# A depthwise convolution moved from VectorE and ScalarE taps into four accumulating matmuls

## What was changed

The tap weights are multiplied into the x projection's weights once (`w_taps`, four 128x128 matrices), and the convolution becomes four projections of `h`, shifted by one token each, that accumulate in one PSUM bank. The three zero columns of padding move from `xpad` to `h_ch`; `xpad` and its copy go. ScalarE reads the bank once, with the convolution's bias. In the loop, taps 0 and 1 stand where the x projection stood (step 3), taps 2 and 3 in step 4, and the dt projection, which uses the same bank, waits for the read-out. In the prologue the dt projection comes first, and the four taps replace the x projection and two filler matmuls.

```diff
-        h_ch = sb("h_ch", [128, B * L])
+        h_ch = sb("h_ch", [128, B * XP])
-        xpad = sb("xpad", [128, B * XP])
+        cw_rows = sb("cw_rows", [128, KW, D]); w_taps = sb("w_taps", [128, KW, D])
...
+        def h_cols(b):
+            return bass.ds(b * XP + KW - 1, L)
...
+            eng.dma_start(cw_rows[:, :, :].rearrange("p k d -> p (k d)"), w_conv.to_broadcast([128, KW * D])).then_inc(
+                S["cw_in"], 16)
             eng.dma_start(ws[:, :, :], w_s).then_inc(S["ws_in"], 16)
...
-            def conv(n, k):
-                src = xpad[:, bass.ds(n * XP + k, L)]
-                dve.wait_ge(S[("cv_a", "cv_b", "cv_c")[k - 1]], n + 1)
-                if k == 3 and not isfirst(n):
-                    dve.wait_ge(S["xc_rdy"], n)
-                a, b = (cv0, cv1) if k % 2 else (cv1, cv0)
-                inc(dve.scalar_tensor_tensor(b[:, :], src, v(V_CW + k), a[:, :], ALU.mult, ALU.add),
-                    ("cv_b", "cv_c", "cv_rdy")[k - 1])
...
                     if after:
-                        if g == 5:
-                            conv(n, 1)
                         if g == 6:
-                            conv(n, 3)
                             biased_scores(n)
...
                     if after:
-                        if g == 5:
-                            conv(n, 2)
                         if g == 6:
                             less_max(n)
...
             inc(last, "xh_tok_rdy")
+            dve.wait_ge(S["win_in"], 16)
+            dve.wait_ge(S["cw_in"], 16)
+            inc(dve.tensor_tensor(w_taps[:, :, :], win[:, W_X:W_X + D].unsqueeze(1).to_broadcast([128, KW, D]),
+                                  cw_rows[:, :, :], ALU.mult), "taps_rdy")
...
             ln_stats(1)
-            conv(0, 1)
-            conv(0, 2)
-            conv(0, 3)
...
-            def x_out(n):
+            def conv_out(n):
                 act.wait_ge(S["pe_x"], n + 1)
-                act.wait_ge(S["set_dve"], 1)
-                go("xpad_rdy", xpad[:, bass.ds(n * XP + KW - 1, L)], bank(n, u_ps[0])[:, :], ACT.Copy)
-
-            def conv_0(n):
-                act.wait_ge(S["xpad_rdy"], n + 1)
                 if not isfirst(n):
-                    act.wait_ge(S["cv_c"], n)
-                go("cv_a", cv0[:, :], xpad[:, bass.ds(n * XP, L)], ACT.Identity, scale=v(V_CW), bias=v(V_CB))
+                    act.wait_ge(S["xc_rdy"], n)
+                go("cv_rdy", cv[:, :], bank(n, u_ps[0])[:, :], ACT.Identity, bias=v(V_CB))
...
-                        if g == 3:
-                            x_out(n)
-                            conv_0(n)
                         if g == 4:
+                            conv_out(n)
                             softplus_sides(n)
...
-            x_out(0)
-            conv_0(0)
             softplus_sides(0)
             softplus_exp(0)
             softplus_log(0)
+            conv_out(0)
             conv_sigmoid(0, 0)
...
+            def conv_taps(n, taps, after, first=work):
+
+                after()
+                if isfirst(n):
+                    pe.wait_ge(S["taps_rdy"], 1)
+                for k in taps:
+                    mm = pe.matmul(bank(n, first)[:, :], w_taps[:, k, :], h_ch[:, bass.ds(n * XP + k, L)],
+                                   start=(k == 0), stop=(k == KW - 1))
+                if KW - 1 in taps:
+                    mm.then_inc(S["pe_x"], 1)
...
                     if after and g == 3:
-                        project(n, W_X, last("h_ch_rdy", n + 1), "pe_x")
+                        conv_taps(n, (0, 1), last("h_ch_rdy", n + 1))
+                    if after and g == 4:
+                        conv_taps(n, (2, 3), nothing)
                     if before and g == 4:
                         gn_mean(b - 1)
                     if after and g == 4:
-                        project(n, W_DT, last("xpad_rdy", n + 1), "pe_dt")
+                        project(n, W_DT, last("cv_rdy", n + 1), "pe_dt")
...
-            project(0, W_X, last("h_ch_rdy", 1), "pe_x", u_ps[0])
-            project(0, W_DT, nothing, "pe_dt", da_ps)
-            keep_clock(2)
+            project(0, W_DT, last("h_ch_rdy", 1), "pe_dt", da_ps)
+            conv_taps(0, range(KW), nothing, u_ps[0])
             scores(0, last("xn_ch_rdy", 1))
```

More of the change, by code:

```diff
@@ L53, with mamba_moe @@
     [0, KW, 1, 1, 1, 1, 1, 1, 2, NG, E]).tolist()
-def mamba_moe(nc, x, xT, const, vec, w_in, w_out, w_r, w_s, b_r, out, dt_moved, u_moved):
+def mamba_moe(nc, x, xT, const, vec, w_in, w_conv, w_out, w_r, w_s, b_r, out, dt_moved, u_moved):
     with ExitStack() as ctx:
@@ L131, in mamba_moe @@
         dtr = sb("dtr", [128, L]); ur = sb("ur", [128, L])
-        cv0 = sb("cv0", [128, L]); cv1 = sb("cv1", [128, L])
+        cv = sb("cv", [128, L])
         sx_t = sb("sx_t", [128, L]); zl = sb("zl", [128, L]); sz_t = sb("sz_t", [128, L]); sg_t = sb("sg_t", [128, L])
@@ L166, in mamba_moe @@
         names = """
-        cst_in vec_in win_in wout_in wr_in ws_in br_in x0_in x_in xch_in
+        cst_in vec_in win_in cw_in taps_rdy wout_in wr_in ws_in br_in x0_in x_in xch_in
         set_dve set_act set_pool consts_ready
@@ L172, in mamba_moe @@
         pe_gparts g_parts_rdy br_hi br_mid br_lo br_left
-        pe_dt sp_pos sp_abs sp_exp sp_ln dtv_rdy pe_x xpad_rdy cv_a cv_b cv_c cv_rdy sx_e sx_l sx_rdy xc_rdy uv_rdy
+        pe_dt sp_pos sp_abs sp_exp sp_ln dtv_rdy pe_x cv_rdy sx_e sx_l sx_rdy xc_rdy uv_rdy
         dt_hi dt_res dt_mid dt_lo u_hi u_res u_mid u_lo dt_parts_out u_parts_out dt_parts_rdy u_parts_rdy
@@ L281, in _ @@
             dve.memset(top2[:, :, :], -1.0)
-            inc(dve.memset(xpad[:, :].rearrange("p (b t) -> p b t", b=B)[:, :, 0:KW - 1], 0.0), "set_dve")
+            inc(dve.memset(h_ch[:, :].rearrange("p (b t) -> p b t", b=B)[:, :, 0:KW - 1], 0.0), "set_dve")
             def ln_stats(n):
@@ L591, in _ @@
             dve.wait_ge(S["sx_rdy"], 1)
-            inc(dve.tensor_tensor(xc[:, 0:L], cv1[:, :], sx_t[:, :], ALU.mult), "xc_rdy")
+            inc(dve.tensor_tensor(xc[:, 0:L], cv[:, :], sx_t[:, :], ALU.mult), "xc_rdy")
             exp_sum(0)
@@ L690, in h_out @@
                 act.wait_ge(S["pe_h"], n + 1)
-                go("h_ch_rdy", h_ch[:, cols(n)], bank(n, g_ps)[:, :], ACT.Identity, scale=v(V_LG), bias=v(V_LB))
+                go("h_ch_rdy", h_ch[:, h_cols(n)], bank(n, g_ps)[:, :], ACT.Identity, scale=v(V_LG), bias=v(V_LB))
             def softplus_sides(n):
@@ L730, in conv_sigmoid @@
                         act.wait_ge(S["xc_rdy"], n)
-                sigmoid(part, n, ("sx_e", "sx_l", "sx_rdy"), sx_t[:, :], cv1[:, :] if part == 0 else sx_t[:, :])
+                sigmoid(part, n, ("sx_e", "sx_l", "sx_rdy"), sx_t[:, :], cv[:, :] if part == 0 else sx_t[:, :])
             def zl_out(n):
@@ L948, in x_silu @@
                 wait_apart(pool, ("sx_rdy", n + 1), ("cv_rdy", n + 1))
-                tt("xc_rdy", xc[:, slot(n)], cv1[:, :], sx_t[:, :], ALU.mult)
+                tt("xc_rdy", xc[:, slot(n)], cv[:, :], sx_t[:, :], ALU.mult)
             def x_dt(n):
@@ L1032, in project @@
                 after()
-                pe.matmul(bank(n, first)[:, :], win[:, w:w + D], h_ch[:, cols(n)], start=True, stop=True).then_inc(
+                pe.matmul(bank(n, first)[:, :], win[:, w:w + D], h_ch[:, h_cols(n)], start=True, stop=True).then_inc(
                     S[done], 1)
+            def conv_taps(n, taps, after, first=work):
[7 more added lines that the diff above has]
+                    mm.then_inc(S["pe_x"], 1)
             def last(name, count):
@@ L1164, in out_res @@
                     pe.wait_ge(S["wout_in"], 16)
-                pe.matmul(work[:, :], wout[:, O_RES:O_RES + D], h_ch[:, cols(b)], start=True, stop=False)
+                pe.matmul(work[:, :], wout[:, O_RES:O_RES + D], h_ch[:, h_cols(b)], start=True, stop=False)
             def out_s(b):
@@ L1274, in _ @@
             for ps, half in zip(LAST_BANKS, HALVES):
-                pe.matmul(ps[:, half], wout[:, O_RES:O_RES + D], h_ch[:, b * L:][:, half], start=True, stop=False)
+                pe.matmul(ps[:, half], wout[:, O_RES:O_RES + D], h_ch[:, b * XP + KW - 1:][:, half], start=True, stop=False)
             gn_spread(b)
@@ L1330 @@
     arrays = {
-        "x": x, "xT": x.reshape(B * L, D).T, "const": const, "vec": vec, "w_in": w_in, "w_out": w_out,
+        "x": x, "xT": x.reshape(B * L, D).T, "const": const, "vec": vec, "w_in": w_in,
+        "w_conv": a["L0_attn_conv_w"][:, 0, :].T.reshape(1, KW * D), "w_out": w_out,
         "w_r": a["L0_ffn_Wr"].transpose(2, 0, 1), "w_s": a["L0_ffn_Ws"].transpose(2, 0, 1),
```

## The program it belongs to

```python
h = _layer_norm(u, ln_g, ln_b)
proj = jnp.einsum('bld,od->blo', h, in_proj_w)
x = proj[..., 0 * DM:1 * DM]
z = proj[..., 1 * DM:2 * DM]
dt_raw = proj[..., 2 * DM:3 * DM]
...
xc = jax.lax.conv_general_dilated(x.transpose(0, 2, 1), conv_w, window_strides=(1,),
        padding=[(KW - 1, 0)], feature_group_count=DM, dimension_numbers=('NCH', 'OIH', 'NCH'))
xc = jax.nn.silu(xc + conv_b[None, :, None]).transpose(0, 2, 1)
dt = jax.nn.softplus(dt_raw)
...
hstate = dA * hstate + dt_t[..., None] * B_t[:, None, :] * x_t[..., None]
y_t = jnp.sum(hstate * C_t[:, None, :], axis=-1)
...
# the experts, on the same normalized tokens; its SiLU gates the Mamba output
xe = jnp.einsum('bsd,eod->bseo', u, Wr) + br
x = x + s * g
```

## Baseline

| what | before |
|---|---|
| time, median of 3 runs | 274.08 us |
| span of the profiled execution | 271.7 us |
| TensorE matmul (PE) busy | 227.7 us, 84% |
| TensorE weight load (PEld) busy | 77.4 us, 28% |
| VectorE (DVE) busy | 239.8 us, 88% |
| ScalarE (ACT) busy | 130.1 us, 48% |
| GpSimd (POOL) busy | 138.5 us, 51% |
| the 12 convolution taps on VectorE (L375) | 13.4 us, 1116 ns each |
| the 64 scans on VectorE (L397) | 91.4 us, 1427 ns each |
| the projections (L1033), 26 matmul records | 13.6 us, 606 ns each |

### Profiler output for the unedited kernel

One profiled execution on the slowest core, in us unless ns is written; L12 is line 12 of the kernel. 1 busy time (PEld: TensorE's weight loads), 2 busy tenths in 40 slices (PEclk: granted clock), 3 DMA queues, 4 the chain that ended last, 5 costly groups with the idle time before them and its releaser, 6 DMA issues.

```text
span 271.7 us, 3457 instructions
## 1 busy us (share of the span) xinstructions
PE 227.7 (84%) x819; PEld 77.4 (28%) x821; DVE 239.8 (88%) x431; ACT 130.1 (48%) x239; POOL 138.5 (51%) x105
## 2 busy tenths in 40 slices
PE   7899969994799999669859999687969986999581
PEld 2532224420222234213212344122222232222130
DVE  3798735999999999999995999999988899999765
ACT  3885443873433778753322788554223354322040
POOL 1020312499633546876375456875484465356532
PEclk9997557997579999979997999797997999999898
DMA  6926420001741000002641000004621000000101
GB/s 184 377 52 77 138 78 1 0 19 35 93 136 29 0 1 5 19 16 47 94 133 39 0 0 0 19 19 64 119 87 42 0 0 0 0 2 0 40 0 39
DMA packets 11438, 13.62 MB, mean 50 GB/s; under 512 B 752, under 2 KB 9632, under 8 KB 11168
## 3 DMA queue, kind: packets, MB, share of 16 engines
q1 hardware_dynamic: 11424, 13.47, 20.3%
HBM read 7.17 MB, written 4.19 MB: 42 GB/s over the span
## 4 chain that ended last, share of the span: by engine, by line
PE 30%; DVE 28%; issue 16%; DMA 13%; SPq 9%; ACT 3%; DVEq 1%; ACTq 0%
PE f_ps L1111 9%; DMA u_moved<-u 8%; DVE hs L397 7%; SPq L232 7%; DVE dbu L389 4%; DMA u_parts<-u_moved 4%; PE y_ps L1146 3%; PE u_ps L1073 3%; PE g_ps L1105 3%; PE da_ps L1073 2%; PE s_ps L1132 2%; DVE cv L375 2%; DVE xg L410 2%; DVE dt L380 2%; SPq L243 2%
## 5 line engine op out<-in xcount | busy, mean ns | idle before, releaser
L920 POOL TENSOR_TENSOR hc<-hs,c_row 128x512 f32<-128x512 f32 x63 | 83.9, 1332 | 95.9 <-DVE hs L397 57.5
L397 DVE TENSOR_TENSOR_SCAN hs<-da,dbu 128x512 f32<-128x512 f32 x64 | 91.4, 1427 | 0.3 <-PE y_ps L1146 0.3
L642 ACT ACTIVATE da<-da_ps,a_neg 128x512 f32<-128x512 f32 x64 | 43.7, 683 | 80.4 <-PE da_ps L1073 75.5
L1111 PE MATMUL f_ps<-xg,wr 128*128 128x512 f32 x128 | 74.9, 670 | 0.0
L410 DVE TENSOR_TENSOR xg<-g_ps,xn_ch 128x512 f32<-128x512 f32 x64 | 42.9, 671 | 11.0 <-PE g_ps L1105 11.0
L389 DVE TENSOR_TENSOR dbu<-u_ps,b_row 128x512 f32<-128x512 f32 x64 | 43.4, 679 | 6.2 <-PE u_ps L1073 4.7
L1105 PE MATMUL g_ps<-g_parts,sel_ex 48*128 48x512 bf16 (+1 forms) x64 | 26.0, 407 | 22.4 <-DVE xg L410 22.2
L1073 PE MATMUL u_ps<-u_parts,sel_ch 96*128 (+1 forms) x60 | 25.0, 417 | 7.4 <-DMA u_parts<-u_moved 7.3
L1111 PEld LDWEIGHTS f_ps<-xg,wr 128*128 128x128 f32 x128 | 26.2, 212 | 15.2 <-issue 6.6
L1105 PEld LDWEIGHTS g_ps<-g_parts,sel_ex 48*128 48x128 bf16 x64 | 6.0, 93 | 68.2 <-issue 67.8
L1073 PE MATMUL da_ps<-dt_parts,sel_ch 96*128 (+1 forms) x60 | 24.8, 413 | 0.0
(11 more groups left out here) (178 smaller groups left out, 296.8 us busy)
## 6 DMA issues: line engine op xcount, KB each, us to landing
dt_moved<-dt SPq DMA_DIRECT2D x12, 128.0 KB
u_moved<-u SPq DMA_DIRECT2D x12, 128.0 KB
dt_parts<-dt_moved SPq DMA_DIRECT2D x4, 384.0 KB, 6.6
u_parts<-u_moved SPq DMA_DIRECT2D x4, 384.0 KB, 3.3
x_tok<-in_x SPq DMA_DIRECT2D x4, 256.0 KB, 4.5
wr<-in_w_r SPq DMA_DIRECT2D x1, 1024.0 KB, 7.6
x_ch<-in_xT SPq DMA_DIRECT2D x1, 1024.0 KB, 8.6
b_row<-bc_rows SPq DMA_DIRECT2D x4, 256.0 KB, 5.2
```

The source lines that it names most:

```text
L397: inc(dve.tensor_tensor_scan(hs[:, g % RING, :], da[:, g % DRING, :], dbu[:, g % 2, :], 0.0, ALU.mult, ALU.add), "scan_done")
L642: act.activation(dst, src, func, **kw).then_inc(S[name], 1)
L920: pool.tensor_tensor(dst, a, b, op).then_inc(S[name], 1)
L1111: mm = pe.matmul(f_ps[:, :], wr[:, e, :], xg[:, e % 2, :], start=False, stop=(e == E - 1))
```

## On the chip

New time over old: 1.0239, so slower.

The changed kernel takes 280.78 us (median of 4 runs, 279.89 to 281.44), against 274.1 us for the kernel before (median of its 4 runs on the same chip): a ratio of 1.0239, 95% interval [1.0193, 1.0285]. It is slower by about 6.6 us (5.3 to 7.8 by the interval). The profiled execution has a span of 278.8 us, against 271.7.

The account below looks back on a forecast made before the run. TensorE was taken to set the pace in steps 3 to 5. Terms +7.8, +2.5, -2.0, about -1.0 and about +0.3 summed to +7.6 us on 274.1, giving 281.5 us, range 277 to 285.

Parts of the forecast that it names:

- Three more projections, +7.8: Steps 3 to 5, loop: three more projections like x's 0.87 us per prepared batch, 2.6 us in three batches, +7.8 us.
- The dt projection must wait for the read-out of the shared bank: Loop, behind the last tap: 1.1 us wait on ScalarE, about 0.4 hidden by group-norm matmul from batch 1 on, +2.5 us.
- VectorE's relief: Loop: three taps per batch leave VectorE, only the third on the chain in batches 1 and 2, -2.0 us; collisions about -1.0.
- The collisions: Loop: with the taps off VectorE, fewer collisions with GpSimd, about -1.0 us, an estimate.
- The prologue, +0.3: Prologue: three VectorE taps (2.33 us) and two ScalarE operations give way to four matmuls and one read-out, about +0.3 us.
- The strongest way to the other side: Loop: engines may alternate as limit; all VectorE tap time leaves the path, near 271 us; faster by over 1%: chance 0.04.

## Review

### Why the prediction was right

The forecast was 281.5 us, slower than before (274.1 us and a sum of +7.6); the kernel takes 280.78 us.

**The main cause.** Per prepared batch the change adds three fp32 projections of 512 tokens, 0.86 us each, in steps 3 and 4, where TensorE is already busy without a gap. With three of the four taps left out of the loop and all else as changed, steps 3 to 9 of the three scanned batches beside which another is prepared became 7.9 us shorter, and the ratio to the kernel before fell from 1.0239 to 1.0006. That is 6.4 us, the loss.

**The account.** Starting from the kernel before, steps 3 to 9 of the three batches changed by -3.5 us when VectorE's loop taps were left out; by +2.7 when the one-tap matmul form with its exposed wait stood in their place; and by +7.9 when the other three taps were added. The sum is +7.1 us, the whole change of these stretches. The loss in the times is 6.6 us, with an interval from 5.3 to 7.8.

**"Three more projections, +7.8."** Measured +7.9. The step was sound: in the stretches that they were put into, TensorE had no idle time (14.0 of 14.0 and 13.0 of 13.0 us), and each projection showed in full. One detail was wrong, with little effect on the sum: the prediction put the granted clock at 1.00 in both stretches, and it was 0.86 on average in batch 0's.

**"The dt projection must wait for the read-out of the shared bank, 1.1 us in batch 0 and 0.7 later, +2.5."** Measured 1.06, 0.80 and 0.83, together 2.7, as the difference between the kernel with one tap as a matmul and the kernel before with only ScalarE's tap. The wait is plain in batch 1 of the changed kernel (timeline: start us, us, engine, line, operation, out<-in, count, idle before it and what ended it):

```profile
108.67 1.88 PE L1025 MATMUL work<-h_ch,w_taps 128*128 x4
110.38 0.28 PE L1147 MATMUL y_ps<-gmv,cst 128*128 128x2 f32 x2
110.58 0.69 ACT L633 ACTIVATE cv<-work,vecs 128x512 f32<-128x512 f32 x1 [1.89 <-PE work L1025]
110.93 1.23 DVE L393 TENSOR_TENSOR_SCAN hs<-da,dbu 128x512 f32<-128x512 f32 x1
111.32 1.12 PE L1016 MATMUL work<-h_ch,win 128*128 x2 [0.66 <-ACT cv L633]
112.38 0.39 PE L1099 MATMUL g_ps<-g_parts,sel_ex 48*128 x1
```

From one spread of the gate to the next (`g_ps`, 107.04 to 112.38) it takes 5.34 us, where the kernel before needed 2.80 (101.63 to 104.43): 1.72 us for two taps, and 0.8 for the wait. The Trainium skill, in "Perfetto Trace Analysis", section "Matmuls", advises that independent groups of matmuls rotate through different PSUM banks, so that one is read out while the next runs; this trace agrees, with 0.66 us of TensorE idle before a projection that shares the bank, and the kernel has given all of its eight PSUM tiles a use already.

**"VectorE's relief gives -2.0 by the third tap and -1.0 by fewer collisions, and nothing in batch 0."** Measured -3.5 in all, 0.47 of it in batch 0. The total was 0.5 us too small, and it was near by luck, since its parts came out otherwise. Leaving out VectorE's taps from the kernel before made batch 1 shorter by 0.60 us from `xg` (VectorE's multiply by the gate) of step 4 to that of step 5, where the first tap stood, and by 1.52 in the next step, where the second and third stood (1.80 and 1.09 us, 2.9 together); the step after that became 0.59 us longer. Of the 11.1 us of tap time that VectorE had in the loop (13.4 less 2.3 in the prologue), only 3.5 came back.

**The collisions.** The prediction had fewer of them; they moved to other instructions. With the first tap (1.56 us in batch 1) gone, the scan behind it met GpSimd's multiply and took 2.10 us instead of 1.21. The 0.59 us come mainly from the group norm's last one-column operation, which took 1.18 us beside a GpSimd multiply, and 0.16 us after its end in the kernel before. In batch 1 of the changed kernel a scan that ran beside GpSimd's multiplies took 2.20 us, and the one before it, while GpSimd stood idle, 1.23 (the same timeline, step 6):

```profile
116.45 1.26 POOL L903 TENSOR_TENSOR hc<-hs,c_row 128x512 f32<-128x512 f32 x1
116.59 2.20 DVE L393 TENSOR_TENSOR_SCAN hs<-da,dbu 128x512 f32<-128x512 f32 x1
...
117.72 2.13 POOL L903 TENSOR_TENSOR zs<-zl,sz_t 128x512 f32 x1
```

Taking an instruction from VectorE leaves GpSimd's work where it is, and it meets the next one. The Trainium skill, in "GPSIMD Engine Reference", section "1. Specifications", lists GpSimd's SBUF interfaces as shared with VectorE, with contention for VectorE instructions that have two SBUF inputs. The trace agrees: the scan and the one-column operations have two inputs in SBUF, and `xg`, which reads one of its two from PSUM, stayed between 0.65 and 0.69 us in all 64 steps of every kernel that was run.

**"The prologue, +0.3."** At a granted clock of 1.00 from 8.5 to 12 us, the changed prologue fetched batch 0's parts at 35.56 and 35.69 us in two executions and the old one between 34.51 and 35.35 us in four, so up to there it costs between 0.2 and 1.2 us. In the profiled execution of the changed kernel it was 36.50, at a granted clock of 0.51. In the times the prologue can't be told from zero: with the old one put back, the ratio was 1.0199 against 1.0239, and the intervals overlap.

**"The strongest way to the other side: the engines take turns as the limit, and VectorE's relief pays for the matmuls, 271 us."** It did not come true for the change as made. It was not empty, though. With the dt projection moved ahead of the taps, all matmuls kept, batches 1 and 2 took 26.38 us from step 3 to step 9 against 26.36 before, and the whole kernel 1.0066 times the time of before. Batch 0 still paid 3.4 us; about 1 us of that is work at the lower clock, an estimate from the 2.1 us that it lasted there, and the rest would fit with VectorE's room in batch 0 (0.47 us of relief). The same exchange in the kernel before, without the matmul form, brought nothing (1.006). So the prediction held for this placement, and more than half of the loss lies in the order of the two projections: 3.6 us in steps 3 to 9, 4.7 of 6.6 us by the ratios. In each of batches 1 and 2 it is 0.8 us of exposed wait and 1.0 us in which VectorE met GpSimd's multiplies less; the second part is read from the traces and not shown by a run of its own.

### What to carry to other kernels

Work moved from VectorE to TensorE is priced by the stretch that receives it, not by the busy shares of the whole: at 84% and 88% overall, one engine had no gap in steps 3 to 5 while the other's relief gave back 3.5 of 11.1 us. Here the two engines took turns as the limit, and what each change cost didn't add up: the same nine matmuls cost 5.2 us beside VectorE's taps and 7.9 us without them, so price a removal and an addition together. When a result must leave a shared PSUM bank before the next matmul, choose the order so that other matmuls cover the read-out; here exchanging the two groups gave back 3.6 us in steps 3 to 9, 4.7 by the ratios. Work taken from VectorE while GpSimd is busy brings less than its duration, since the next instruction may meet the same GpSimd multiply: even an operation on one value per channel took 1.08 us there instead of 0.16.

### What the runs showed of the hardware that I had not expected

The granted clock of TensorE differs between executions in stretches with the same work: in the prologue, from 8.5 to 12 us, it was 0.51 in one execution of the new prologue, which is almost all at the lower level (1.2 GHz), and 1.00 (2.4 GHz) in another, and TensorE was busy in all of it in both (3.50 of 3.50 us). Just before, it had been idle for 2.02 us in the first and 1.50 us in the second, waiting for the normalized tokens:

```profile
7.95 0.63 PE L1010 MATMUL g_ps<-cst,xh_tok 128*128 128x128 f32 x4 [2.02 <-DVE xh_tok L545]
```
```profile
7.82 0.63 PE L1011 MATMUL g_ps<-cst,xh_tok 128*128 128x128 f32 x4 [1.50 <-DVE xh_tok L545]
```

The length of that gap doesn't settle it. With one tap in the loop and the same prologue, the gap was 2.04 us and the granted clock stayed at 1.00; with the old prologue and matmuls added in the loop, the gap was 1.87 us and the granted clock fell to 0.53.

The same happened where the loop had not been changed, behind the fetch of the next batch's parts at the end of batch 1. The kernel before and the changed kernel had nearly the same gap on TensorE, and then took 0.60 and 0.39 us for the same matmul:

```profile
143.19 0.60 PE L1073 MATMUL u_ps<-u_parts,sel_ch 96*128 x1 [2.56 <-DMA u_parts<-u_moved]
```
```profile
149.61 0.39 PE L1067 MATMUL u_ps<-u_parts,sel_ch 96*128 x1 [2.52 <-DMA u_parts<-u_moved]
```

The pair of fp32 matmuls behind it took 1.91 and 1.02 us. From `xg` of step 14 to that of step 15, the first took 5.39 us at a granted clock of 0.68 and the second 3.84 us at 1.00. One such window moved the span by 1.5 us. Steps 3 to 9 of batches 1 and 2 repeated to 0.02 us within each kernel, at mean granted clocks from 0.87 to 1.00 in them, so the time from step to step separated the kernels better than their spans did.
